# Two recurrent layers with a mixture of experts: setup operands on their own queue, a stationary gate, the output bias on DVE, three residual tiles

**Trace summary.** How to read it: one execution, slowest core, us unless ns; L and a number is a source line. 1 busy time by engine, 2 the same in 40 slices (tenths; PEclk the granted TensorE clock), 3 DMA queues, 4 the chain that set the end, 5 groups by cost and what they waited for, 6 DMA issues and landing times.

```text
span 2665.8 us, 32451 instructions; the slowest of 8 cores (2631.5 to 2665.8 us)
## 1 busy us (share of the span) xinstructions
PE 2032.2 (76%) x10416; PEld 975.3 (37%) x10416; DVE 920.0 (35%) x1873; ACT 816.6 (31%) x1217; POOL 538.7 (20%) x544
## 2 busy tenths in 40 slices
PE   0025788887878879678978959869599696886998
PEld 0012443443434344224433424334244342433444
DVE  0035566665666665442212212212122121121222
ACT  0013474656657466451111102111011110111111
POOL 0000000000000000102413324324134241322442
PEclk9997798898999889889989979989799898898999
DMA  9931699886888866482184582673924829366100
GB/s 146 108 92 41 95 149 153 141 162 116 148 118 146 125 113 127 112 185 83 58 188 132 131 201 68 130 186 79 233 78 101 222 78 220 107 156 177 49 24 1
DMA packets 89801, 331.74 MB, mean 124 GB/s; under 512 B 48582, under 2 KB 49350, under 8 KB 78376
## 3 DMA queue, kind: packets, MB, share of 16 engines
q0 software_dynamic: 71168, 277.26, 54.5%
q1 hardware_dynamic: 18472, 52.41, 5.7%
HBM read 1202.59 MB, written 129.63 MB: 500 GB/s over the span
## 4 chain that ended last, share of the span: by engine, by line
PE 57%; DMA 16%; DVE 8%; issue 7%; ACT 6%; SPq 5%; DVEq 0%; POOL 0%; ACTq 0%; POOLq 0%
PE ps L727 17%; PE ps L746 17%; PE ps L453 8%; DMA out<-x1g,oi 8%; DMA wsl<-wbf,widx 6%; PE ps L604 4%; SPq L277 3%; PE ps L735 2%; PE ps L498 2%; SPq L279 2%; DVE xi L1195 2%; DMA wsl<-wt,widx 1%; ACT aa L858 1%; DVE bst L1119 1%; ACT aa L856 1%
## 5 line engine op out<-in xcount | busy, mean ns | idle before, releaser
L727 PE MATMUL ps<-wsl,xgT 128*128 128x512 bf16 x2496 | 632.8, 400 | 228.6 <-DMA wsl<-wt,widx 185.6
L746 PE MATMUL ps<-wsl,hT 128*128 128x512 bf16 x2496 | 596.4, 382 | 0.0
L1031 ACT ACTIVATE hb<-ps 128x512 bf16<-128x512 f32 x312 | 186.3, 597 | 1225.5 <-PE ps L727 1225.5
L1569 DVE COPY hT<-ps 128x512 bf16<-128x512 bf16 x312 | 132.4, 424 | 1085.7 <-PE ps L735 1085.7
L727 PEld LDWEIGHTS ps<-wsl,xgT 128*128 128x128 bf16 x2496 | 248.2, 101 | 549.1 <-issue 292.6
L746 PEld LDWEIGHTS ps<-wsl,hT 128*128 128x128 bf16 x2496 | 233.9, 99 | 226.0 <-issue 8.7
L319 POOL DMA_INDIRECT wsl<-wbf,widx x156 | 168.1, 1077 | 337.8 <-PE ps L746 273.6
L319 POOL DMA_INDIRECT wsl<-wt,widx x156 | 155.1, 994 | 379.1 <-PE ps L746 295.0
L604 PE MATMUL ps<-w_W_out,xi_bf 128*128 128x512 bf16 x512 | 140.7, 424 | 63.7 <-DVE xi_bf L1211 63.7
L339 POOL DMA_INDIRECT xsd<-xn1b,idx x32 | 32.9, 1028 | 706.8 <-DVE idx L1337 700.4
L453 PE MATMUL ps<-xi_bf,w_W_ga 128*128 128x512 bf16 x512 | 131.9, 412 | 19.7 <-ACT aa L856 19.6
(11 more groups left out here) (195 smaller groups left out, 2186.8 us busy)
## 6 DMA issues: line engine op xcount, KB each, us to landing
wbf<-wt POOLq DMA_DIRECT2D x32, 2048.0 KB, 40.4
xr<-x SPq DMA_DIRECT2D x32, 512.0 KB, 7.9
x1d<-xr SPq DMA_DIRECT2D x32, 512.0 KB, 34.5
s2d<-cc SPq DMA_DIRECT2D x16, 512.0 KB, 7.9
s2d<-aa SPq DMA_DIRECT2D x16, 512.0 KB, 3.7
wsl<-wt,widx POOLq DMA_INDIRECT x156, 2.1
wsl<-wbf,widx POOLq DMA_INDIRECT x156, 2.9
w_W_in<-W_in POOLq DMA_DIRECT2D x2, 1024.0 KB, 14.6
```

What stands on the lines that cost most here:

```text
L727: mm = pe.matmul(pb[:, :], k.xgT[t % 2][:, ic * 128:(ic + 1) * 128], k.wsl[j][:, ic * 512:(ic + 1) * 512], start=(ic == 0), stop=(ic == FC ...
L746: mm = pe.matmul(B.tile[4 + 2 * (tq % 2) + n][:, :], k.hT[q % 2][:, hh * 128:(hh + 1) * 128], k.wsl[jq][:, 4096 + hh * D + n * 512:4096 + ...
L1031: a.activation(k.hb[g % 2][:, :], pb[:, :], AF.Gelu).then_inc(free, 1)
L1569: v.tensor_copy(k.hT[g % 2][:, :], pb.bitcast(BF16)[:, 0:512]).then_inc(free, 1)
```

**Timings so far.**

| | before |
|---|---|
| time, median of 3 | 2672.24 us (2669.19 to 2692.75) |
| profiled execution | 2666.82 us, span 2665.8 us (core 5) |
| spans of the 8 cores | 2631.5 to 2665.8 us |
| PE, DVE, ACT busy | 76%, 35%, 31% |
| 0 to 154 us | PE 0.00 us busy, DMA engines 0.96 busy |
| 154 to 406 us | PE 158.50 us busy, granted clock 0.82, DMA 0.52 |
| 406 to 986 us | PE 479.69 us busy, granted clock 0.91, DMA 0.81 |
| 1205 to 2666 us | PE 1225.30 us busy, granted clock 0.93, DMA 0.49 |

**Task.**

```python
x = L0_attn_x                                   # (8, 4096, 1024)
# layer 0
xn = layernorm(x)
q, k, v = xn @ softmax(basis@qc.T, 0), ...      # 128 wide each
M = sigmoid(decay)*M + outer(k_t, v_t)          # linear recurrence over t
s = (q_t @ M) @ (basis@oc.T).T * out_scale
z = per-channel MLP of xn @ Win + bin, then @ Wout + bout
x = x + s * silu(z)                             # x1
# layer 1
xn = layernorm(x)
xi = xn @ W_in + b_in
gx, ga = sigmoid(xi @ W_gx + b_gx), sigmoid(xi @ W_ga + b_ga)
a = exp(-8 * ga * softplus(a_param))
h_t = a_t*h_{t-1} + sqrt(1 - a_t**2)*gx_t*xi_t  # scan over t
s = h @ W_out + b_out                           # s2
e = argmax(xn @ Wg + bg)                        # one of 8 experts for each token
z = gelu(xn @ W1[e]) @ W2[e]                    # 1024 -> 4096 -> 1024
x = x + s * silu(z)
```

**Change tried.** Setup's 16 operands are issued by ACT and not behind the 20 others on SP, of which one (k128) goes; GpSimd waits for all of them before it loads the layer-1 weights. Expert 0 is no longer cast ahead: its tile 0 gathers fp32 rows, and the cast copies hold experts 1 to 7. The gate's product has the gate as its stationary operand, so the logits come out transposed (8 x 512), are copied to SBUF and transposed back by TensorE; argmax and rank follow later in phase A. The bias of W_out is no longer a two-row matmul in each half: DVE adds it to the gathered rows of s2. x1 and s2 have three tiles, not two.

```diff
-    ("tilei", [128, NT], F32), ("k128", [128, NG], F32),
+    ("tilei", [128, NT], F32),
@@ sp_program
-    for n, _, _ in SETUP:
-        s.dma_start(k.su[n], k.small_in[n][:, :]).then_inc(k.small_ld, 16)
...
+    wait_chunks(s, k)
+    s.dma_start(k.bo[:, :], k.bo_in[:, :]).then_inc(k.bo_ld, 16)
@@ act_setup
+    for n, _, _ in SETUP:
+        a.dma_start(k.su[n], k.small_in[n][:, :]).then_inc(k.small_ld, 16)
     act_set(nc, SET_NLEXP)
@@ pool_program
+    g.wait_ge(k.small_ld, 16 * N_SMALL)
     for n in L1W:
...
-    for j in CAST_J:
-        pool_cast(nc, k, 0, j)
@@ pool_weights
-    src = k.wbf[j] if j in CAST_J else k.wt[j]
-    pool_gather(nc, k, k.w_mld[j], k.wsl[j][:, :], src[:, :], k.widx[:, t:t + 1], k.last_w)
+    if t and j in CAST_J:
+        pool_gather(nc, k, k.w_mld[j], k.wsl[j][:, :], k.wbf[j][:, :], k.widx[:, t:t + 1], k.last_b)
+    else:
+        pool_gather(nc, k, k.w_mld[j], k.wsl[j][:, :], k.wt[j][:, :], k.widf[:, t:t + 1], k.last_w)
@@ pool_x1s2 (and in the same way pool_store, dve_oi, dve_out)
-    g, i = nc.gpsimd, t % 2
+    g, i = nc.gpsimd, t % YR          # YR = 3
     g.wait_ge(k.oi_rdy, t + 1)
-    if t >= 2:
-        g.wait_ge(k.o_st[i], 16 * (t // 2))
+    if t >= YR:
+        g.wait_ge(k.o_st[i], 16 * (t // YR))
@@ pe_logits
     for ic in range(FC):
-        mm = pe.matmul(B.tile[b][:, sb * NEXP:(sb + 1) * NEXP], k.xTf[:, ic * 128:(ic + 1) * 128],
-                       k.sm["wgt"][:, ic * NEXP:(ic + 1) * NEXP], start=(ic == 0), stop=(ic == FC - 1))
+        mm = pe.matmul(B.tile[b][0:NEXP, sb * 128:(sb + 1) * 128], k.sm["wgt"][:, ic * NEXP:(ic + 1) * NEXP],
+                       k.xTf[:, ic * 128:(ic + 1) * 128], start=(ic == 0), stop=(ic == FC - 1))
...
+def pe_lt(nc, k, c):
+    pe, B = nc.tensor, k.banks
+    pb, full = B.open(pe, ("lt", c), 2)
+    for sb in range(NSUB):
+        tr = pe.transpose(pb[:, sb * NEXP:(sb + 1) * NEXP], k.lgT[:, sb * 128:(sb + 1) * 128],
+                          k.sm["idf"][0:NEXP, 0:NEXP])
+    tr.then_inc(full, 1)
@@ pe_wout
         for ic in range(FC):
-            pe.matmul(..., start=(ic == 0), stop=False)
-        pe.matmul(pb[:, :], k.ones2[32:34, :], k.brow[32:34, nsl], start=False, stop=True).then_inc(full, 1)
+            mm = pe.matmul(..., start=(ic == 0), stop=(ic == FC - 1))
+        mm.then_inc(full, 1)
@@ pe_a
+    if tail:
+        pe_lt(nc, k, c)
     if rec:
         pe_ga(nc, k, d, 2)
-    if tail:
-        pe_rank(nc, k, c)
     if rec:
         pe_ga(nc, k, d, 3)
         pe_ga(nc, k, d, 4)
     if front:
         pe_tr0(nc, k, 4 * f + 2)
         pe_tr0(nc, k, 4 * f + 3)
+    if tail:
+        pe_rank(nc, k, c)
@@ DVE
+def dve_lgt(nc, k, c):               # in phase G, where dve_logits was
+    v = nc.vector
+    pb, free = k.banks.wait_full(v, ("lg", c))
+    v.wait_ge(k.x1_rdy, 8 * c + 8)
+    v.tensor_copy(k.lgT[:, :], pb[0:NEXP, :]).then_inc(free, 1)
...
+    # dve_logits now in phase A after min 0 and 1, dve_rank after the fourth tr0
@@ dve_out
+    v.wait_ge(k.s2g_ld[i], 16 * (t // YR + 1))
+    st.mark(v.tensor_tensor(k.s2g[i][:, :], k.s2g[i][:, :], k.bo[:, :], OP.add))
+    st.settle()
     v.wait_ge(k.y_free, 2 * t + 2)
     st.mark(v.tensor_tensor(k.th[:, :], k.th[:, :], k.s2g[i][:, :], OP.mult))
@@ dve_tables
+    st.mark(v.tensor_scalar_mul(neg, k.ne[:, :], 1.0 / 128.0))   # tilei in place of k128
...
-    st.mark(v.tensor_scalar_add(k.widx[:, :], t7, OOB))
+    st.mark(v.tensor_scalar_add(k.widf[:, :], t7, OOB))
+    st.mark(v.tensor_scalar(k.widx[:, :], t7, OOB - 128.0, 0.0, OP.add, OP.max))
```

More of the change, by code:

```diff
@@ L40 @@
 RB = 5
+YR = 3
 OOB = float(1 << 20)
@@ L60 @@
     ("decay", [128, 1], F32), ("oscale", [128, 1], F32), ("apT", [128, FC], F32),
-    ("winf", [128, FC * 128], F32), ("woutf", [128, D], F32), ("bout2", [34, D], F32), ("m2", [34, 2], F32),
+    ("winf", [128, FC * 128], F32), ("woutf", [128, D], F32), ("bout2", [2, D], F32), ("m2", [2, 2], F32),
 )
@@ L128, in declare @@
     k.small_in = {n: ext("in_" + n, s, d) for n, s, d in SMALL + SETUP}
+    k.bo_in = ext("bo", [128, D])
     k.l1w_in = {n: ext(n, [128, FC * D]) for n in L1W}
@@ L131, in declare @@
     k.out = nc.dram_tensor("out", [T, D], F32, kind="ExternalOutput").ap()
-    k.wbf = {j: scr(f"wbf{j}", [NEXP * 128, WCOL], BF16) for j in CAST_J}
+    k.wbf = {j: scr(f"wbf{j}", [(NEXP - 1) * 128, WCOL], BF16) for j in CAST_J}
     k.x1d = scr("x1d", [T, D], F32)
@@ L154, in semaphores @@
     k.lgs, k.oh_rdy, k.idx_rdy, k.pha, k.tab = s("lgs"), s("oh_rdy"), s("idx_rdy"), s("pha"), s("tab")
-    k.m_zero = s("m_zero")
+    k.m_zero, k.bo_ld = s("m_zero"), s("bo_ld")
     k.w_mld = [s(f"w_mld{j}") for j in range(NJ)]
     k.xg_ld = [s(f"xg_ld{i}") for i in range(2)]
-    k.x1g_ld = [s(f"x1g_ld{i}") for i in range(2)]
-    k.s2g_ld = [s(f"s2g_ld{i}") for i in range(2)]
-    k.o_st = [s(f"o_st{i}") for i in range(2)]
+    k.x1g_ld = [s(f"x1g_ld{i}") for i in range(YR)]
+    k.s2g_ld = [s(f"s2g_ld{i}") for i in range(YR)]
+    k.o_st = [s(f"o_st{i}") for i in range(YR)]
     k.oi_rdy, k.mm2, k.tanh, k.y_free, k.fin = s("oi_rdy"), s("mm2"), s("tanh"), s("y_free"), s("fin")
@@ L173, in tiles_always @@
     k.widx = S("widx", [128, NT], U32)
+    k.widf = S("widf", [128, NT], U32)
     k.xidx = S("xidx", [128, NT], U32)
@@ L209, in tiles_a @@
     k.accf = k.tmp[1]
+    k.lgT = k.tmp[0][0:NEXP, :]
     k.qT = S("qT", [128, TC], BF16)
@@ L225, in tiles_a @@
     k.woutb = S("woutb", [128, D], BF16)
-    k.brow = S("brow", [34, D], BF16)
-    k.ones2 = S("ones2", [34, 128], BF16)
+    k.brow = S("brow", [2, D], BF16)
+    k.ones2 = S("ones2", [2, 128], BF16)
     k.b1p = S("b1p", [128, 8], F32)
@@ L253, in tiles_a @@
     k.wTb = k.xi_bf[:, 0:1024]
-    k.btmp = k.aa[0:34, 0:D]
+    k.btmp = k.aa[0:2, 0:D]
 def tiles_m(nc, k, es):
@@ L265, in tiles_m @@
     k.hT = [S(f"hT{i}", [128, 512], BF16) for i in range(2)]
-    k.x1g = [S(f"x1g{i}", [128, D], F32) for i in range(2)]
-    k.s2g = [S(f"s2g{i}", [128, D], F32) for i in range(2)]
+    k.x1g = [S(f"x1g{i}", [128, D], F32) for i in range(YR)]
+    k.s2g = [S(f"s2g{i}", [128, D], F32) for i in range(YR)]
     k.th = S("th", [128, D], F32)
+    k.bo = S("bo_row", [128, D], F32)
 def sp_program(nc, k):
@@ L293, in sp_program @@
                 s.dma_start(k.s2d[g * 128:(g + 1) * 128, :], k.s2t[g % NSUB]).then_inc(k.s2_st[g % NSUB], 16)
-    s.wait_ge(k.o_st[0], 16 * ((NT + 1) // 2))
-    s.wait_ge(k.o_st[1], 16 * (NT // 2))
+    wait_chunks(s, k)
+    s.dma_start(k.bo[:, :], k.bo_in[:, :]).then_inc(k.bo_ld, 16)
+    for i in range(YR):
+        s.wait_ge(k.o_st[i], 16 * len(range(i, NT, YR)))
 def sp_load(nc, k, g):
@@ L311, in pool_cast @@
 def pool_cast(nc, k, e, j):
-    rows = slice(e * 128, (e + 1) * 128)
-    nc.gpsimd.dma_start(k.wbf[j][rows, :].rearrange("p (a b) -> p a b", b=2048),
-                        k.wt[j][rows, :].rearrange("p (a b) -> p a b", b=2048)).then_inc(k.cast_st, 16)
+    nc.gpsimd.dma_start(k.wbf[j][(e - 1) * 128:e * 128, :].rearrange("p (a b) -> p a b", b=2048),
+                        k.wt[j][e * 128:(e + 1) * 128, :].rearrange("p (a b) -> p a b", b=2048)).then_inc(k.cast_st, 16)
 def pool_gather(nc, k, sem, dst, src, idx, last):
@@ L325, in pool_program @@
     k.last_xs, k.last_tok = g.to_reg(NEXP * T - 1), g.to_reg(T - 1)
-    k.last_w = g.to_reg(NEXP * 128 - 1)
+    k.last_w, k.last_b = g.to_reg(NEXP * 128 - 1), g.to_reg((NEXP - 1) * 128 - 1)
+    g.wait_ge(k.small_ld, 16 * N_SMALL)
     for n in L1W:
@@ L351, in pool_program @@
     if CAST_J:
-        g.wait_ge(k.cast_st, 16 * NEXP * CASTS_IT)
+        g.wait_ge(k.cast_st, 16 * (NEXP - 1) * CASTS_IT)
     for i in range(XR):
@@ L374, in pool_program @@
     wait_chunks(g, k)
-    g.wait_ge(k.m_zero, 6)
+    g.wait_ge(k.m_zero, 2 + 2 * YR)
     pool_x1s2(nc, k, 0)
@@ L421, in pool_store @@
     g.wait_ge(k.fin, t + 1)
-    g.indirect_dma_start(k.out[:, :], bass.IndirectOffsetOnAxis(k.oi[:, t % 4:t % 4 + 1], 0), k.x1g[t % 2][:, :], None,
-                         bounds_check=k.last_tok, oob_is_err=False).then_inc(k.o_st[t % 2], 16)
+    g.indirect_dma_start(k.out[:, :], bass.IndirectOffsetOnAxis(k.oi[:, t % 4:t % 4 + 1], 0), k.x1g[t % YR][:, :], None,
+                         bounds_check=k.last_tok, oob_is_err=False).then_inc(k.o_st[t % YR], 16)
 def pe_setup(nc, k):
@@ L600, in pe_wout @@
     for n in range(2):
-        nsl = slice(n * 512, (n + 1) * 512)
         pb, full = B.open(pe, ("wo", g, n), n)
         for ic in range(FC):
-            pe.matmul(pb[:, :], k.h_bf[:, ic * TC + sb * 128:ic * TC + (sb + 1) * 128],
-                      k.w["W_out"][:, ic * D + n * 512:ic * D + (n + 1) * 512], start=(ic == 0), stop=False)
-        pe.matmul(pb[:, :], k.ones2[32:34, :], k.brow[32:34, nsl], start=False, stop=True).then_inc(full, 1)
+            mm = pe.matmul(pb[:, :], k.h_bf[:, ic * TC + sb * 128:ic * TC + (sb + 1) * 128],
```

(48 more changed lines are left out.)

**Effect.** The kernel now needs 4.9% less time.

| | before | after |
|---|---|---|
| time, median of 4 | 2670.72 us (2666.23 to 2692.75) | 2588.88 us (2538.78 to 2777.13) |
| ratio of times | | 0.9506, 95% interval 0.9439 to 0.9573 |
| profiled execution | 2666.82 us, span 2665.8 | 2543.63 us, span 2542.6 |

In two of the four runs after, one die ran at a lower clock for much of the time, so the median says little there; the ratio, and the times given for the experiments, leave such runs out. It puts the change at 132 us of 2671, to about 2539 us. The forecast was 2505 us, 2475 to 2537: the right side, but 34 us too low.

What follows compares the result with a forecast made beforehand. Bound by waiting at the start, TensorE with short waits in the chunk stages, TensorE and weight gathers at expert changes in the expert stage. Sum: 2672 - 135 - 19 - 15 - 3 + 5 = 2505 us, range 2475 to 2537.

Steps and rivals of the forecast that it cites:

- term of 5 us: Last entry of the sum: later rank and one more DVE pass together cost about 5 us.
- chunk stages: Eight stages taken as bound by TensorE with short waits; gate to give 19 us there, bias matmuls 15.
- Start: Setup before the first product: operands on two queues, weights held back, first product at about 19 us, 135 us off.
- Not casting expert 0: Expert 0's 4 casts counted among what choked the setup queue; the sum has no cost for tile 0's fp32 gathers.
- DVE's bias add: Expert stage: one more DVE pass, which with the later rank costs about 5 us.
- Bias matmuls: 64 matmuls go, at 0.24 to 0.45 us each: 15 to 28 us, counted as 15.
- Gate: Gate's product: 16 records from 3.23 to about 2.0 us, 32 times, 38 us; half hidden behind other waits, so 19 us.
- Third tile: Expert stage: GpSimd's 42.27 us store wait hid behind transfers still flowing, so the third tile gives 3 us in all.

**Why the forecast had the side right and the time wrong.**

The main cause of the gain is the start. Before, 36 small operands and 12 bulk transfers by GpSimd shared the DMA engines from the first microsecond, and the first product began at 154.2 us. With the bulk transfers held back until the operands had landed it began at 16.5 us. This part alone, put into the kernel before, took its time to a ratio of 0.9598, 107 of the 132 us.

The forecast of 2505 us was 34 us too low because it left out what two parts of the change cost: 28 us at the entry to the expert stage, for which its sum had no term, and 21 us for DVE's add of the bias, which it had inside a term of 5 us. The chunk stages, which gained 8 us more than forecast, hid a part of the miss.

- **Start, 135 us forecast: right, 137.6 measured.** Holding the bulk transfers back is what does it. Without that wait, with two queues and the casts of expert 0 gone, the first product came at 69.3 us and the kernel took 2593.7 us; with the wait, and these casts issued behind it, it came at 16.4 to 18.5 us. What the second queue gives was not measured by itself. The Trainium skill, "DMA: Bandwidth & Descriptors", section "Issuing engines are not separate DMA queues", says that transfers of different issuing engines run on the same 16 DMA engines and interleave; the 69.3 us with two queues agree.
- **Not casting expert 0: the step that failed most, left out of the sum.** The forecast's sum has the early start at its full 135 us and nothing for tile 0's weights. Tile 0 now gathers four more slabs as fp32, the DMA engines are still full when the last s2 is stored, that store lands after 29 us and not 3, and the experts begin 28 us later on core 5. With the casts put back right behind the layer-1 weights the entry is 11 us, but some 45 us are lost in the first chunk, where the casts stand before the second chunk's rows of x.
- **DVE's bias add: the other step that failed, put at part of 5 us, measured at 21.** The forecast called it one more DVE pass. DVE was busy for only 35% of the span, but the add stands ahead of the copy of xgT in DVE's order, and TensorE waits for that copy in every other tile: 21.6 us in 16 waits. Without the add the expert stage of core 5 fell from 1478.6 to 1457.4 us, and that of the eight cores by 19 us on average.
- **Bias matmuls, 15 us forecast: about 23.** At the same granted clock of 0.92, a chunk takes 108.9 us with them (the kernel before, core 0) and 106.1 without (the changed kernel with the old gate, core 3), seven times 2.8, and the last chunk's output products 3.7 us less. What they gave, the add took back.
- **Gate, 19 us forecast: about the size, by luck and a wrong mechanism.** The forecast compared 16 records at 3.23 us, read in the first chunk, with 2.0 us for the new form, which it had scaled to the faster pace. But 3.23 was the lower clock (granted 0.50), not the form: in steady chunks 16 records take 1.9 us in both. What differs with the form is the granted clock. In the first chunk it is 0.73 with the new form and 0.50 with the old over 35 us, worth some 7 us (4 to 9 by core) to the first scan carry; after it, it is 0.92 to 0.93 on all cores of the changed kernel, and 0.87 to 0.92, with 106 to 110 us a chunk, where only the old gate (and the old places of argmax and rank) is put back. In all the old gate was slower by 25 us by the ratios, 0.9600 against 0.9506, with overlapping intervals, and its chunk stages by 4 to 31 us by core; only the part in the first chunk is seen on every core. The Trainium skill, "TensorE: Matmul & The Clock Gate", section "What's actually happening", gives two levels, 1.2 and 2.4 GHz. The granted clock of 0.50 and 1.00 in the stretches with a group of 3.17 us and one of 1.86 us agrees; the times differ by 1.7, not by 2.
- **Third tile, 3 us forecast: nothing in the expert stage, as argued, and 2 us lost at the entry.** With two tiles in the changed kernel the expert stage took 1477.2 us against 1478.6; GpSimd waited 288 us for stores, and TensorE was not held up longer for it. The two memsets more that the third pair of tiles needs stand ahead of the first expert product and take 2.1 us.

On core 5 the terms are -137.6 (start), -42.2 (chunk stages: bias about 23, gate and clock the rest), +28.2 (entry) and +23.6 (expert stage, of which the add is 21). Open is how much of the 28 us at the entry belongs to the fp32 gathers alone: with the start's part alone in the kernel before the entry was 9.3 to 29.2 us, so shorter chunk stages, which leave the same transfers less time, probably have some part in it. Why the form of the gate's product goes with the granted clock of the later chunks, and why the cores of one program fall in two groups, is not settled either.

**What to carry to other kernels.**

Where the first compute waits for small operands, ask what bulk transfers run beside them, and hold those back; a second queue alone was not enough here. A cast taken out of an early, crowded stretch comes back as a larger transfer later: look at what the DMA engines do at that place, and which store or barrier stands behind it. For an operation added to a mostly idle engine, its share of busy time says little; look for what stands behind it in that engine's order and who waits for that.

**What the runs showed of the hardware.**

- One issue of a small DMA took 32.79 us while bulk transfers kept the DMA engines busy (share 0.96 over 154 us), and 0.24 to 1.27 us with none in flight.
- The fp32 gate product took the same time with 8 moving columns as with 128: 16 records of a group in 1.9 us at the higher clock and 3.2 at the lower. With 8 columns the granted clock stayed at 0.50 over a stretch of the first chunk in which TensorE was busy for 23.5 of 35 us (20.4 in the changed kernel with the old form); with 128 columns it rose to 1.00 within such a stretch, with TensorE busy for 17.2 us of it.
- The same program had cores with granted clocks of 0.87 and 0.92 in its chunk stages, in one run, and 109.8 and 106.1 us a chunk to go with them; the kernel before had 0.90 and 0.92, with 110.7 and 108.9.
